# Two-layer decoder on one core: the scan and chain loops written out, and the order of waits changed

**Trace summary.** The page is one execution under the profiler, slowest core; times in us unless marked ns, Lnnn a source line. Parts: engine busy times, 40 slices in busy tenths (PEclk is TensorE's granted clock), DMA queues, the critical chain, the costliest instruction groups (busy, mean ns, idle before and its releaser), DMA issues. The chain is left out here.

```text
span 2077.8 us, 42933 instructions
## 1 busy us (share of the span) xinstructions
PE 1724.4 (83%) x13103; PEld 1091.5 (53%) x13103; DVE 1479.5 (71%) x4098; ACT 953.2 (46%) x3204; POOL 362.8 (17%) x301
## 2 busy tenths in 40 slices
PE   6998899998999888769465888888699888975995
PEld 2333455545555444446232556555466666664885
DVE  5888788868885899533688587877566666740776
ACT  3553355525553455212376566556455554521220
POOL 0553054404551255100000000000000000003111
PEclk9999999999999899955687789999899999976998
DMA  5343133312331122020580000000011111004330
GB/s 212 99 121 104 44 89 89 86 48 69 96 89 34 31 61 58 3 71 1 154 196 0 1 2 0 0 0 1 1 59 45 40 61 40 1 1 122 116 116 9
DMA packets 79279, 123.05 MB, mean 59 GB/s; under 512 B 17806, under 2 KB 49935, under 8 KB 75600
## 3 DMA queue, kind: packets, MB, share of 16 engines
q1 hardware_dynamic: 77360, 117.68, 19.4%
q0 software_dynamic: 1824, 4.21, 0.6%
HBM read 89.31 MB, written 31.24 MB: 58 GB/s over the span
## 5 line engine op out<-in xcount | busy, mean ns | idle before, releaser
L1796 POOL TENSOR_TENSOR scan_out<-scan_out,bc 128x512 f32<-128x512 f32 x256 | 324.8, 1270 | 519.7 <-DVE gs L1268 390.8
L1308 DVE TENSOR_TENSOR_SCAN scan_out<-gbank,dbx 128x512 f32<-128x512 f32 x256 | 313.2, 1223 | 12.8 <-ACT gbank L771 1.7
L1934 PE MATMUL ybank<-scan_out,ident 128*128 128x512 f32 x512 | 284.4, 638 | 39.1 <-POOL scan_out L1796 38.0
L1895 PE MATMUL cbank<-gs,a_part 128*128 128x8 f16 x5120 | 174.9, 167 | 29.8 <-DVE gs L1300 21.9
L1272 DVE TENSOR_TENSOR dbx<-um,bc 128x504 f32<-128x504 f32 x256 | 175.8, 687 | 13.6 <-ACT hstate L781 13.3
L771 ACT ACTIVATE gbank<-ee,a_coef 128x504 f32<-128x504 f32 x256 | 174.5, 682 | 8.2 <-issue 4.5
L805 ACT ACTIVATE s_cur<-cbank 128x16 f32<-128x16 f32 x256 | 47.1, 184 | 277.9 <-PE cbank L1895 277.9
L1895 PEld LDWEIGHTS cbank<-gs,a_part 128*128 128x128 bf16 x5120 | 153.8, 98 | 38.2 <-DVE gs L1300 32.2
L1815 POOL DMA_INDIRECT xs_dram<-x_row,pos_u x16 | 15.7, 981 | 861.9 <-DVEq L1733 857.3
L1888 PEld LDWEIGHTS cbank<-pparts,identb 128*128 128x128 bf16 x768 | 68.0, 102 | 186.4 <-issue 169.3
L1934 PEld LDWEIGHTS ybank<-scan_out,ident 128*128 128x128 f32 x512 | 79.0, 193 | 114.1 <-POOL scan_out L1796 110.5
(11 more groups left out here) (288 smaller groups left out, 3502.0 us busy)
## 6 DMA issues: line engine op xcount, KB each, us to landing
bc<-bcd SPq DMA_DIRECT2D x64, 512.0 KB, 4.9
w<-in_w SPq DMA_DIRECT2D x11, 1024.0 KB, 4.9
xs_dram<-no_row SPq DMA_DIRECT2D x1, 8995.0 KB, 56.8
kT_dram<-x_row SPq DMA_DIRECT2D x32, 256.0 KB, 5.5
v_dram<-v_stage SPq DMA_DIRECT2D x32, 256.0 KB, 4.4
x_kT<-kT_dram SPq DMA_DIRECT2D x8, 1024.0 KB, 4.9
x_v<-v_dram SPq DMA_DIRECT2D x8, 1024.0 KB, 4.9
v_ctx<-in_ctxT SPq DMA_DIRECT2D x32, 128.0 KB, 4.4
```

The lines of the kernel that those rows point to most:

```text
L1308: dve.tensor_tensor_scan(hh[:, u % 2].rearrange("p b t -> p (b t)"), gbank[u % 2][:, :], dbx[:, u % 2].rearrange("p b t -> p (b t)"), 0.0, ...
L1796: pool.tensor_tensor(hc[:, u % 2, :], hh[:, u % 2].rearrange("p b t -> p (b t)"), bc[:, u // 4, 1, :], ALU.mult).then_inc(hc_ready, 1)
L1895: ins = pe.matmul(cbank[u % 2][:, m * B:(m + 1) * B], a_parts[a][:, k, m * P:(m + 1) * P], gs2[:, g, k * B:(k + 1) * B], start=False, stop ...
L1934: pe.matmul(ybank[u % 4][:, :], ident[:, :], hc[:, u % 2, :], start=False, stop=True, skip_group_check=True).then_inc(hc_used, 1)
```

**Old kernel.**

| | us |
|---|---|
| median of 3 runs | 2081.97 (2080.33 to 2083.69) |
| the profiled execution's own time | 2079.56 |
| its span, first to last instruction | 2077.8 |
| PE busy in it | 1724.4 (83%) |
| DVE busy | 1479.5 (71%) |
| ACT busy | 953.2 (46%) |
| POOL busy | 362.8 (17%) |

**Reference program.**

```python
# part 1: selective scan, 512 inner channels x 16 states per position
A_bar = 1.0 + A[None] * dt_t[..., None]
h = A_bar * h + (B_t[:, None, :] * dt_t[..., None]) * x_t[..., None]
y_t = jnp.sum(C_t[:, None, :] * h, axis=-1)
...
# part 2: a cell with a nonlinear state, position after position
r = decay * r + kt * vt
inp = (qt * r).reshape(B, D) @ Wi.T + bi
gate = jax.nn.sigmoid(inp @ Wg.T + bg)
blended = gate * state + (1.0 - gate) * inp
state = jnp.tanh(blended @ A.T + inp @ Bm.T)
out = state @ Wo.T + bo
```

**Change tried.** All hardware loops of these stages are written out as straight code, 64 steps each. Second, the waits are asked for in another order, so that another one of them stands on the instruction itself: POOL's `contract` asks for `gs_ready` and `dbx_ready` first, `second_half` for `gsf_done` first, `stateless` for `v_copied` first, `values` for `st_copied` first, `values_out` for `v_full` first. Third, in stages 1 to 3 DVE's waits for `h_saved` and `hc_ready` move from ahead of `gated` and of the scan to ahead of `second_half`, and those for `h_in` and `abar_ready` from ahead of `gated` to the scan. No arithmetic changes.

```diff
@@ SyncE (the same for stage 3) @@
-                    with sp.Fori(1, NS // 2) as i:
+                    for i in range(1, NS // 2):
                         load_rows(i, True)
@@ ScalarE @@
+                    act.wait_ge(v_full, TC * (s - 1) + 8 * i + u + 1)
                     if u % 4 == 0:
                         act.wait_ge(v_stored[u // 4], 16 * ((NS // 2) * (s - 1) + i + 1))
-                    act.wait_ge(v_full, TC * (s - 1) + 8 * i + u + 1)
...
-                    with act.Fori(int(s in (1, 2)), NS // 2 - 1) as i:
+                    for i in range(int(s in (1, 2)), NS // 2 - 1):
                         steps(i, False)
@@ VectorE @@
-                def second_half(tt):
-
+                def second_half(tt, j=None):
+
+                    dve.wait_ge(gsf_done, tt + 1)
                     dve.wait_ge(gs_first, tt + 1)
-                    dve.wait_ge(gsf_done, tt + 1)
+                    if j is not None:
+                        dve.wait_ge(h_saved, TC * s + j + 1)
+                        dve.wait_ge(hc_ready, TC * s + j + 4)
...
                     jj = TC * s + j
-                    dve.wait_ge(hc_ready, jj + 4)
+                    if s == 0:
+                        dve.wait_ge(h_saved, jj + 1)
+                        dve.wait_ge(hc_ready, jj + 4)
+                    else:
+                        dve.wait_ge(h_in, jj + 1)
+                        dve.wait_ge(abar_ready, jj + 1)
                     dve.wait_ge(dbx_ready, jj + 1)
...
                 def scan_waits(j):
 
-                    jj = TC * s + j
-                    dve.wait_ge(abar_ready, jj + 1)
-                    dve.wait_ge(h_in, jj + 1)
-                    dve.wait_ge(h_saved, jj + 1)
+                    dve.wait_ge(h_in, TC * s + j + 1)
+                    dve.wait_ge(abar_ready, TC * s + j + 1)
...
-                            if not end:
+                            if s == 0 and not end:
                                 scan_waits(j + 1)
...
-                with dve.Fori(0, NS // 2 - 1) as i:
-                    own.enter(i, 3 * (s == NCH))
+                for i in range(NS // 2 - 1):
                     steps(i, False)
-                    own.leave(NS // 2 - 1)
@@ GpSimd @@
-                    pool.wait_ge(scans, jj + 3)
-                    pool.wait_ge(hc_used, jj + 1)
                     if not last:
                         if s:
                             pool.wait_ge(gs_ready, 64 * (s - 1) + j + 2)
                         pool.wait_ge(dbx_ready, jj + 2)
+                    pool.wait_ge(scans, jj + 3)
+                    pool.wait_ge(hc_used, jj + 1)
...
-                with pool.Fori(0, NS // 2 - 1) as i:
+                for i in range(NS // 2 - 1):
@@ TensorE @@
-                    pe.wait_ge(st_copied, TC * (s - 1) + j + 1)
                     if s in (1, 2) and not first:
                         pe.wait_ge(v_copied, TC * (s - 1) + j)
+                    pe.wait_ge(st_copied, TC * (s - 1) + j + 1)
...
-                else:
-                    with pe.Fori(0, NS // 2 - 1) as i:
-                        steps(i, False)
+                for i in range(NS // 2 - 1):
+                    steps(i, False)
```

More of the change, by code:

```diff
@@ L1337, in steps @@
                         if s and not end:
-                            second_half(TC * (s - 1) + j + 1)
+                            second_half(TC * (s - 1) + j + 1, j + 1 if s < NCH else None)
                 if s < NCH:
@@ L1349, in _ @@
                 if s:
-                    second_half(TC * (s - 1))
-                if s < NCH:
+                    second_half(TC * (s - 1), 0 if s < NCH else None)
+                if s == 0:
                     scan_waits(0)
-                with dve.Fori(0, NS // 2 - 1) as i:
-                    own.enter(i, 3 * (s == NCH))
+                for i in range(NS // 2 - 1):
                     steps(i, False)
-                    own.leave(NS // 2 - 1)
                 steps(NS // 2 - 1, True)
@@ L1912, in values @@
                         pe.wait_ge(in_wv, 16)
+                    pe.wait_ge(st_copied, TC * (s - 1) + 8 * i + u + 3)
                     if u % 4 == 0:
                         pe.wait_ge(v_in[u // 4], 16 * ((NS // 2) * (s - 1) + i + 1))
-                    pe.wait_ge(st_copied, TC * (s - 1) + 8 * i + u + 3)
                     for k in range(KD):
@@ L1970, in _ @@
                     cell(0, 0)
-                if s == 0:
-                    for i in range(NS // 2 - 1):
-                        steps(i, False)
-                else:
-                    with pe.Fori(0, NS // 2 - 1) as i:
-                        steps(i, False)
+                for i in range(NS // 2 - 1):
+                    steps(i, False)
                 steps(NS // 2 - 1, True)
```

**Outcome.** Change in run time: -2.7%.

The changed kernel takes 2028.0 us, median of 4 runs (2018.62 to 2033.84); the kernel before took 2082.41 beside it (4 runs). The ratio is 0.9731 [0.9703, 0.9759]. The profiled execution took 2033.84 us, with a span of 2032.1 against 2077.8.

A forecast was written before the change was run, and what follows sets the result against it. Engines waiting for each other in rings, none full, bound the five stages; savings of 17.8, 18.6, 2.9, 10.0 and 2.0 (stages 1, 2, 3, 4, 0) sum to 51.3 us, so 2028.3 profiled, 2030.7 for the runs, range 2018 to 2045.

The forecast's parts named there:

- The value ring: Stages 1, 2: PE's `stateless` load, ACT's tanh and values copy, back to PE; 2.46 us a step, at most 2.12 after.
- DVE's hold by POOL: Stages 1 to 3: `gated` ends just behind POOL's product; floor of 2.16 us a step, 2.17 taken.
- the POOL ring: Stages 1 to 3: `second_half`, POOL, `stateless`, tanh, `gated`, over two steps; 4.41 us in stage 3's loop, 4.28 after.
- The pace of 2.30: Rival: written-out code in stages 1 to 3 stays at 2.30 us a step; 2059.1 us, chance 0.14.
- The waits moved to `second_half`: DVE, stages 1 to 3: POOL's product and ACT's save are done by then, so these cost nothing.
- Stage 4: Last stage, a bare chain: 10.0 us saved, 8.2 from written-out steps and 1.8 from `second_half`'s wait.
- Stage 0: First stage: POOL starts sooner behind `drive` and ends 0.09 us earlier; 2.0 us saved, at most 5.7.
- Late code: Rival: straight code reaches the engines too late, a 0.38 us gap in each of 280 steps; 2137 us, chance 0.05.
- The time behind stage 4 as it was: Sign of being right: the time after the last of the five stages stays unchanged.

The follow-up runs named there:

- PE loops: The changed kernel with TensorE's hardware loops kept in stages 1 to 4: 2042.43 us, ratio 0.9783 to the kernel before.

**Why the prediction held, step by step.**

**The value ring** was read rightly as the bound of stages 1 and 2, and it went: "at most 0.76 + 1.25 + 0.11 = 2.12" came out as 0.79 + 1.14 + 0.05 = 1.98, with the 1.14 that ACT takes where it needn't wait (PE loops). The sum mixed two starts: its 0.11 ends at the load of `stateless`, and its 0.76 begins at the first product, 0.15 later in the earlier trace rows (402.59 and 402.74) and 0.03 later in the changed kernel. The "at most" was thus not safe, and did no harm.

**What took its place** was named rightly, DVE's hold by POOL, and mis-sized by little: 2.17 taken, 0.25 + 1.27 + 0.64 = 2.16 read from the earlier trace rows, 2.14 measured. With 63 steps that is 1.9 us a stage; the forecast of 17.8, 18.6 and 2.9 us became 19.3, 20.5 and 5.0. That the POOL ring would be 4.28 was right to 0.01, and that the hold's floor lay above it was not: they coincide. The ring over the scan's end and the decay was missed, and cost nothing only because it is as long as the others. That VectorE would be full wasn't seen either, and cost nothing only because its own 2.10 lies just below.

**The pace of 2.30**, the first rival, is real: it is what straight code gives with POOL's old order. But the prediction's working for it, a POOL ring of 4.59, was the wrong ring. The same 0.39 from `second_half` to POOL stands in the hold (0.39 + 1.27 + 0.64 = 2.30), and the hold was what bound, as the kernel with POOL's old order shows: there the POOL ring would be 0.09 shorter, and the pace didn't follow. Both gave 2.30, so the price was right for a reason that wasn't. In the earlier trace rows the mark was in view: `gated` takes 0.24 and ends with POOL.

**The waits moved to `second_half`** cost nothing there, as argued: it starts 0.59 behind `drive` with them and without. The scan, which got the waits for the entry and the decay, now starts 0.21 behind `second_half` instead of 0.18; that isn't on the hold's path, so it cost nothing yet. Undoing the moves costs 9.5 us, some 1.5 of them in gaps of another kind.

**Stage 4**: 9.8 against 10.0, with both of its parts found: 8.1 us of loops, all VectorE's, and 1.8 of the order of `second_half`'s waits.

**Stage 0**: 3.2 against 2.0, inside its bounds (0 and 5.7).

**Late code** isn't there in the changed kernel. In its stages 1 to 4 neither DVE, ACT nor POOL has a gap marked "issue"; before, ACT had five in stage 1 alone, as the one in the earlier trace rows. TensorE has 21 in stage 4 of at most 0.24 us, but 18 also with its loops and the new order. By the Trainium skill ("Runtime: NRT & Kernel Launch", section Instruction fetch mechanics), cited in the prediction, a taken branch breaks the fetching of code and crossing from block to block is mostly hidden. For the changed kernel the trace agrees. In no straight kernel is there a gap in every step, as this rival's price had it. But the gap of the earlier trace rows need not be the mark of a loop's end, as the prediction read it: the straight kernel with the old order has three like it and `gated` with its old waits five, none behind a loop, at distances of whole multiples of 128 VectorE instructions. Three of the places are the same in both kernels, so the gaps go with the place in the code. These two kernels have nine VectorE instructions in a step and the changed one eight, of which 128 is a multiple; that the place then always falls on a part of the step that hides it isn't shown. At 1.2 and 1.5 us in all the gaps are small, but they look like this rival's mechanism, and nothing in the prediction's working accounts for their absence from the changed kernel.

**"The time behind stage 4 as it was"** failed in the first profile by 10.9 us and held in the second by 0.6. The forecast of 2030.7 thus met 2028.0 with two misses that cancel in part: the stages gave 57.8 us where 51.3 was summed, and part of the runs had the lower clock behind them. In the later runs of the same kernel, on another chip, the ratio was 0.9706 [0.9682, 0.9731], which of 2082 us would be 61.

**What to carry to other kernels.**

List every ring through a step, the holds between engines among them, with its sum, and ask of a pace that you explain whether two sums give it; an instruction that takes longer than its twin and ends together with another engine's is the mark of a hold. After the change add up each engine's own work in a step as well: here one was full, and a sum that fitted hid it. Of several waits put the one that ends last on the instruction, and look at the instructions that come out and not at the code, since a loop with register values can turn the order round. Judge an edit of 5 us by the steps of its stage where the total moves by 10 us with the granted clock.

**What the runs showed of the hardware.**

Waits met ahead of the instruction cost time even when only the last of them is late: POOL 0.39 instead of 0.24 us behind `second_half`, `gated` 0.32 instead of 0.22 behind the tanh, `second_half` 0.10 instead of 0.04 behind `gsf`, POOL 0.17 instead of 0.07 behind `drive`. VectorE's register work in a loop cost 0.13 us a step in stage 4 (1.31 against 1.18), TensorE's 0.18 in stages 1 and 2 (0.97 against 0.79 from the load of `stateless` to the tanh) and nothing in stage 3. An operation of 16 columns on VectorE with two inputs in SBUF, started while GpSimd's product ran, ended 0.02 to 0.04 behind that product whether it started 0.31 or 0.20 ahead of its end, while the scan ran beside it at its 1.22. And 280 steps of straight code more brought no gap in the issue of VectorE, ScalarE or GpSimd in the changed kernel, but three and five of 0.16 to 0.41 on VectorE in two other straight kernels, always whole multiples of 128 of its instructions apart.
